# Two buffers for the input rows, smaller rings, and a weighted choice of TensorE's next work

## The diff under test

It gives the input rows of the recurrence two buffers in place of one, so the load of a unit waits for the unit two before it, and the small tensors are packed into one. The ring of query operands goes from 6 to 4 steps and that of maxima from 4 to 3. Maxima may be two steps ahead of the scores (three before), and the second bound, in columns of keys, goes from 16384 to 209860. Scores and jobs may each hold five banks of PSUM (three before). The ranking in `on_pe()` becomes a sum of worths for each kind of work, and the largest is taken. Counters of maxima and scores become one for each half of TensorE's rows, so that the halves may be taken in either order.

```diff
-Q_RING = 6
-SPAN_RING = 4
+Q_RING = 4
+X_ROWS = 2
+SPAN_RING = 3
...
-MOST = {"max": 4, "scores": 3, "job": 3}
+MOST = {"max": 4, "scores": 5, "job": 5}
...
-MAX_AHEAD = 3
-AHEAD = 32 * SPAN
+MAX_AHEAD = 2
+AHEAD = 209860
 LEAD = 1.0
-SOON, TWO, DVE_LOW, ACT_LOW, JOB_DVE = 60, 400, 1200, 400, 0
+SOON, TWO = 0, -1400
 REDUCE, EXP = 600, 480
+WORTH = {"max": 2100, "dve": 1.0, "scores": 1750, "act": 1.25, "half": 0, "pv": -150, "stay": -4300, "two":
+         100, "ring": 150, "last": -1950, "job": 600, "age": 0.052, "same": 1200, "after": -1050, "rest": 0}
...
-        op(("load_x", u), ("z.norm", u - 1))
-        op(("ln.stats", u, LN_X), ("load_x", u))
+        op(("load_x", u), ("z.norm", u - X_ROWS))
+        op(("ln.stats", u, LN_X), ("load_x", u), ("ln.norm", u - 1, LN_X))
...
+    def one_read(m, t):
+
+        s = MAXIMA[m][0]
+        read[s] = read.get(s, 0) + 1
+        last_read[s] = max(last_read.get(s, 0), t)
+        if read[s] == 2 * (MAXIMA_UPTO[s] - (MAXIMA_UPTO[s - 1] if s else 0)):
+            done(("all maxima", s), last_read[s])
...
+        if not now:
+            n = min(can, key=lambda n: can[n][0])
+            return (can[n][0], "PE", n, can[n][1])
         behind = free["DVE"] - t + REDUCE * (sum(1 for h, f in zip(holder, bank_free) if h == "max" and f == never))
         left = free["ACT"] - t + EXP * (sum(1 for h, f in zip(holder, bank_free) if h == "scores" and f == never))
-        two = "pv" in now and (ready_pv(summed + 1) <= t + TWO or scored >= summed + PROBS and not score_left[1:] or
-                               LAST_TILE[TILES[summed][0]] == summed)
-        if not now:
-            n = min(can, key=lambda n: can[n][0])
-        elif "job" in now and now["job"][1][0] in ("shift", "out"):
-            n = "job"
-        elif "max" in now and behind < DVE_LOW:
-            n = "max"
-        elif "scores" in now and left < ACT_LOW:
-            n = "scores"
-        elif division == "half":
-            if two:
-                n = "pv"
-            elif "job" in now and behind > JOB_DVE:
-                n = "job"
-            else:
-                n = next(n for n in ("scores", "max", "pv", "job") if n in now)
-        elif "pv" in now and (division == "pv" or two):
-            n = "pv"
-        elif "job" in now:
-            n = "job"
-        else:
-            n = next(n for n in ("scores", "max", "pv") if n in now)
+        worth = {}
+        if "max" in now:
+            worth["max"] = WORTH["max"] - WORTH["dve"] * behind + WORTH["half"] * (division == "half")
+        if "scores" in now:
+            worth["scores"] = WORTH["scores"] - WORTH["act"] * left + WORTH["half"] * (division == "half")
+        if "pv" in now:
+            worth["pv"] = (WORTH["pv"] + WORTH["stay"] * (division == "pv") +
+                           WORTH["two"] * (ready_pv(summed + 1) <= t + TWO) +
+                           WORTH["ring"] * (scored >= summed + PROBS) +
+                           WORTH["last"] * (LAST_TILE[TILES[summed][0]] == summed))
+        if "job" in now:
+            k = now["job"][1]
+            worth["job"] = (WORTH["job"] + WORTH["age"] * (t - ready["PE"][k]) + WORTH["same"] * (division == "full") +
+                            WORTH["after"] * (division == "pv") + WORTH["rest"] * (k[-1] == 1 and k[0] not in WHOLE) +
+                            (1e6 if k[0] in ("shift", "out") else 0))
+        n = max(worth, key=lambda n: worth[n])
         return (can[n][0], "PE", n, can[n][1])
...
-            sp.dma_start(a_x, rows(x, 0)).then_inc(x_loaded, 16)
+            sp.dma_start(a_x[0], rows(x, 0)).then_inc(x_loaded[0], 16)
...
-                    sp.wait_ge(x1_ready, u)
-                    sp.dma_start(a_x, rows(x, u)).then_inc(x_loaded, 16)
+                    if u >= X_ROWS:
+                        sp.wait_ge(x1_ready, u - X_ROWS + 1)
+                    sp.dma_start(a_x[u % X_ROWS], rows(x, u)).then_inc(x_loaded[u % X_ROWS], 16)
...
-                    act.wait_ge(scored, exps)
+                    act.wait_ge(scored[i % 2], PAIRS * tile + i // 2 + 1)
...
-                    dve.wait_ge(m_full, reduced)
+                    dve.wait_ge(m_full[half], m + 1)
```

More of the change, by code:

```diff
@@ L271, in schedule @@
     last_max = last_score = 0.0
+    read, last_read = {}, {}
     never = float("inf")
@@ L407, in schedule @@
                 bank_free[k[3]] = end
-                s = MAXIMA[k[1]][0]
-                if k[4] and k[1] + 1 == MAXIMA_UPTO[s]:
-                    done(("all maxima", s), end)
+                one_read(k[1], end)
             else:
@@ L446, in schedule @@
             last_max = max(last_max + 1, half_free[how] + PE_SEEN)
-            ready["DVE"][("reduce", maxed, how, b, not max_left)] = last_max
+            ready["DVE"][("reduce", maxed, how, b)] = last_max
             if not max_left:
@@ L509, in build @@
         shift_rows = sb("shift_rows", [SHIFT_BASE + HG * MAX_ROWS, CHUNK], F16)
[L510 to L521, removed]
+        small = sb("small", [P, 4 * 3 + 2 + 5 * UT * (6 + 2 + 3) + UT + CT * 3])
+        bound, bound_pow, bound_exp, qk_scale = small[:, 0:4], small[:, 4:8], small[:, 8:12], small[:, 12:14]
+        stats = small[:, 14:14 + 30 * UT].rearrange("p (l t v) -> p l t v", l=5, t=UT)
+        mean_var = small[:, 14 + 30 * UT:14 + 40 * UT].rearrange("p (l t v) -> p l t v", l=5, t=UT)
+        var_eps, neg_mean, rstd = (small[:, 14 + n * UT:14 + (n + 5) * UT].rearrange("p (l t) -> p l t", l=5)
+                                   for n in (40, 45, 50))
+        minus_half = small[:, 14 + 55 * UT:14 + 56 * UT]
+        h_last = small[:, 14 + 56 * UT:14 + 56 * UT + CT].rearrange("p (k a) -> p k a", a=1)
+        x_last = small[:, 14 + 56 * UT + CT:14 + 56 * UT + 3 * CT].rearrange("p (l k a) -> p l k a", l=2, a=1)
         span_max = sb("span_max", [P, SPAN_RING, TT * HG, TOKENS // SPAN])
@@ L525, in build @@
         inv_sum = sb("inv_sum", [P, 2, TT, HG])
-        rows_ = sb("rows", [P, 18 * ROW + CT])
+        rows_ = sb("rows", [P, 19 * ROW + CT])
         def tok(n):
@@ L533, in chan @@
             return rows_[:, n * ROW:(n + 1) * ROW].rearrange("p (k t) -> p k t", k=CT)
-        a_x = tok(0)
+        a_x = [tok(0), rows_[:, 18 * ROW + CT:19 * ROW + CT].rearrange("p (t d) -> p t d", t=UT)]
         a_stream = [tok(1), tok(2)]
@@ L573, in build @@
         x2_dram = nc.dram_tensor("x2_rows", (TOKENS, DIM), F32, kind="Internal").ap()
-        gates_loaded, rest_loaded, x_loaded = sem("gates_loaded"), sem("rest_loaded"), sem("x_loaded")
+        gates_loaded, rest_loaded = sem("gates_loaded"), sem("rest_loaded")
+        x_loaded = [sem(f"x_loaded{b}") for b in range(X_ROWS)]
         consts_ready, units_ready = sem("consts_ready"), sem("units_ready")
@@ L603, in build @@
         q_loaded = [sem(f"q_loaded{b}") for b in range(Q_RING)]
-        m_full, span_reduced = sem("m_full"), sem("span_reduced")
+        m_full = [sem(f"m_full{h}") for h in range(2)]
+        scored = [sem(f"scored{h}") for h in range(2)]
+        span_reduced = sem("span_reduced")
         neg_ready, part_ready, shift_ready, shift_copied = (sem(n) for n in ("neg_ready", "part_ready", "shift_ready",
@@ L607, in build @@
         shift_placed = [sem(f"shift_placed{b}") for b in range(2)]
-        scored, exp_done, masked, pv_done, pv_cleared = (sem(n) for n in ("scored", "exp_done", "masked", "pv_done",
-                                                                           "pv_cleared"))
+        exp_done, masked, pv_done, pv_cleared = (sem(n) for n in ("exp_done", "masked", "pv_done", "pv_cleared"))
         o_copied, recip_ready, attn_ready = sem("o_copied"), sem("recip_ready"), sem("attn_ready")
@@ L685, in _ @@
                     if s >= Q_RING:
-                        sp.wait_ge(scored, HG * (LAST_TILE[s - Q_RING] + 1))
+                        for half in range(2):
+                            sp.wait_ge(scored[half], PAIRS * (LAST_TILE[s - Q_RING] + 1))
                     for half in range(2):
@@ L721, in settle @@
                 pool.wait_ge(pool_step, steps[0])
-            settle(nc.gpsimd.memset(minus_half[:], -0.5))
+            settle(nc.gpsimd.memset(minus_half, -0.5))
             ready = [0]
@@ L760, in _ @@
                 settle(nc.gpsimd.memset(bound_exp[:, col:col + 1], e))
-            settle(nc.gpsimd.memset(x_last[:], 0.0))
+            settle(nc.gpsimd.memset(x_last, 0.0))
             const(nc.gpsimd.memset(v_aug[:, :, :, HD:VW], 1.0))
@@ L766, in normalize @@
                 settle(nc.gpsimd.tensor_scalar(var_eps[:, ln], mean_var[:, ln, :, 1], EPS, None, ALU.add))
-                settle(nc.gpsimd.tensor_tensor(rstd[:, ln], var_eps[:, ln], minus_half[:], ALU.pow))
+                settle(nc.gpsimd.tensor_tensor(rstd[:, ln], var_eps[:, ln], minus_half, ALU.pow))
                 for j in range(UT):
@@ L779, in _ @@
                     pool.wait_ge(bound_ready, 1)
```

(27 more changed lines are left out.)

## The computation

```python
def reference(x, ...):
    x = x + s4_block(layernorm(x))      # four gates, scan over tokens, z = x + o*h, norm, gamma, beta
    x = x + ffn(layernorm(x))           # sigmoid(xr @ W_r) * (relu(xk @ W_k)**2 @ W_v), xr/xk mix with x_prev
    x = x + attention(layernorm(x))     # causal softmax over all earlier tokens, 16 heads of 16
    x = x + ffn(layernorm(x))
    return x
```

## Baseline

| what | value |
|---|---|
| median of 3 runs | 1975.01 us (1973.81 to 1975.77) |
| profiled execution | 1972.19 us, span 1970.3 us |
| TensorE (PE) busy | 1814.6 us, 92% |
| VectorE (DVE) busy | 1580.4 us, 80% |
| ScalarE (ACT) busy | 1322.9 us, 67% |
| GpSimd (POOL) busy | 487.1 us, 25% |
| reduces of the maxima (line 1109) | 2304 x 637 ns = 1324.8 us busy |
| exponentials (line 939) | 2304 x 566 ns, 1137.9 us busy |
| pv matmuls (line 1357) | 4608, 565.5 us busy |

### One profiled run, no edit

One profiled execution on the slowest core, in us unless ns is written; L12 is line 12 of the kernel. 1 busy time (PEld: TensorE's weight loads), 2 busy tenths in 40 slices (PEclk: granted clock), 3 DMA queues, 4 the chain that ended last, 5 costly groups with the idle time before them and its releaser, 6 DMA issues.

```text
span 1970.3 us, 34268 instructions
## 1 busy us (share of the span) xinstructions
PE 1814.6 (92%) x12684; PEld 752.2 (38%) x12684; DVE 1580.4 (80%) x3150; ACT 1322.9 (67%) x2721; POOL 487.1 (25%) x796
## 2 busy tenths in 40 slices
PE   3769899999999999999999999999999999999873
PEld 2655454554434433343433333333322233222122
DVE  3346595599999999999999999999999999998001
ACT  1215367337776777777677777778788887888870
POOL 4344334544232141314311221201100011100002
PEclk7878799999999999999999999999999999999997
DMA  3030200302000200020011000020000000000000
GB/s 88 27 60 23 49 28 12 65 28 56 27 7 7 55 21 14 12 51 21 7 39 19 16 23 16 6 36 12 16 5 1 1 1 12 12 1 1 1 1 16
DMA packets 58043, 44.03 MB, mean 22 GB/s; under 512 B 8853, under 2 KB 57877, under 8 KB 57877
## 3 DMA queue, kind: packets, MB, share of 16 engines
q1 hardware_dynamic: 57876, 41.85, 9.0%
HBM read 24.52 MB, written 16.78 MB: 21 GB/s over the span
## 4 chain that ended last, share of the span: by engine, by line
PE 68%; DVE 15%; ACT 4%; issue 2%; SPq 1%; POOL 1%; DMA 1%; POOLq 0%; DVEq 0%; ACTq 0%
PE psum L1357 21%; PE psum L1304 14%; DVE span_max L1109 13%; PE psum L1336 11%; PE psum L1166 10%; PE psum L1172 8%; ACT probs L939 3%; PE psum L1160 2%; DVE rows L1077 1%; PE psum L1311 1%; PE psum L1366 1%; SPq L691 1%; POOL rows L769 0%; PE psum L1319 0%; SPq L680 0%
## 5 line engine op out<-in xcount | busy, mean ns | idle before, releaser
L1109 DVE TENSOR_REDUCE span_max<-psum 128x1 f32<-128x512 f32 (+3 forms) x2304 | 1324.8, 637 | 77.5 <-PE psum L1304 47.2
L939 ACT ACTIVATE probs<-psum 128x512 f32<-128x512 f32 (+3 forms) x2304 | 1137.9, 566 | 344.9 <-PE psum L1336 341.1
L1304 PE MATMUL psum<-k_stack,q_stack 48*128 48x512 f16 (+3 forms) x2304 | 573.5, 370 | 19.7 <-DVE span_max L1109 10.5
L1336 PE MATMUL psum<-q_stack,k_stack 50*128 50x512 f16 (+3 forms) x2304 | 546.5, 364 | 30.4 <-ACT probs L939 21.9
L1357 PE MATMUL psum<-probs,v_aug 128*17 128x512 f32 (+3 forms) x4608 | 565.5, 564 | 1.2 <-POOL probs L847 0.6
L1304 PEld LDWEIGHTS psum<-k_stack,q_stack 48*128 48x128 f16 x2304 | 157.8, 93 | 526.2 <-DVE span_max L1109 440.5
L1336 PEld LDWEIGHTS psum<-q_stack,k_stack 50*128 50x128 f16 x2304 | 160.6, 94 | 245.6 <-ACT probs L939 195.3
L847 POOL TENSOR_SCALAR_AFFINE_SELECT probs<-probs 128x512 f32<-128x512 f32 x128 | 83.0, 650 | 671.9 <-ACT probs L939 671.6
L1357 PEld LDWEIGHTS psum<-probs,v_aug 128*17 128x17 f32 x4608 | 77.8, 95 | 142.8 <-issue 104.8
L1160 PE MATMUL psum<-ident,rows 128*128 128x128 f32 x256 | 48.2, 319 | 60.2 <-POOL rows L769 59.0
L1311 PE MATMUL psum<-mask_keys,mask_rows 64*128 64x64 bf16 x1024 | 99.3, 193 | 0.0
(11 more groups left out here) (113 smaller groups left out, 1412.2 us busy)
## 6 DMA issues: line engine op xcount, KB each, us to landing
k_stack<-k_parts SPq DMA_DIRECT2D x48, 128.0 KB, 4.5
q_stack<-q_parts SPq DMA_DIRECT2D x192, 32.0 KB, 2.1
rows<-in_x SPq DMA_DIRECT2D x16, 256.0 KB, 2.6
x_rows<-rows SPq DMA_DIRECT2D x16, 256.0 KB, 2.1
rows<-x_rows SPq DMA_DIRECT2D x16, 256.0 KB, 2.6
q_parts<-rows SPq DMA_DIRECT2D x32, 128.0 KB, 2.0
k_parts<-rows SPq DMA_DIRECT2D x32, 128.0 KB, 2.0
out<-rows SPq DMA_DIRECT2D x16, 256.0 KB, 2.2
```

Source lines behind the costliest of these rows:

```text
L939: act.activation(probs[:, tile % PROBS, i, q0:], bank(b)[:, q0:], ACT.Exp, scale=SCALE / QK_SCALE).then_inc(exp_done, 1)
L1109: nc.vector.tensor_reduce(span_max[:, s % SPAN_RING, row:row + 1, k0 // SPAN:k0 // SPAN + 1], bank(b)[:, 0:k1 - k0], AX.X, ALU.max).then_i ...
L1304: ins = nc.tensor.matmul(bank(b)[:, 0:k1 - k0], q_stack[row:row + SCORE_ROWS, s % Q_RING, u, qt * P:(qt + 1) * P], k_stack[row:row + SCORE ...
L1336: nc.tensor.matmul(bank(b)[:, q0:], k_stack[row:row + STACK, g * PAIRS + u, j * P:(j + 1) * P], q_stack[row:row + STACK, s % Q_RING, u, q0 ...
```

## Timing with the edit

Run time went down by 3.5%.

The changed kernel takes 1905.58 us (1899.78 to 1907.31) against 1974.57 us: a ratio of 0.9645, 95% interval 0.9623 to 0.9667, 69 us less. The profiled execution spans 1904.9 us where the one of before spans 1970.3 us, so 65.4 us are to be found in the traces.

A forecast was written before the change was run, and what follows sets the result against it. VectorE's stream of maxima plus an unchanged tail was taken to set the end. From 1975 us, savings of 7, 18 and 4 us gave 1946; 4 us kept back for tiling changes made 1950 us, range 1915 to 1984 us.

The forecast's parts named there:

- a tail that the change leaves alone: After the last maximum: VectorE's 72.6 us wait, about 128 exponentials at 0.566 us each, was to stay unchanged.
- the banks 4 us: Maxima's waits for TensorE, 47.2 us in all: up to five score banks and deeper queues should save 4 us.
- The term of 18 us in 300:500: VectorE idles 50.4 us in 300:500; maxima running further ahead under the looser bound were to fill 18 us.
- The start, 7 us: Second row buffer loads the next unit during normalization; from waits of 8.8 us (VectorE) and 59.0 us (TensorE), 7 us saved.
- VectorE's busy time, taken as fixed: Before the last maximum, time could be won only where VectorE idles: 50.4 us in 300:500, 18.2 us in 500:800, and the start.
- More changes of tiling: On TensorE: more tiling changes were expected, since a second weighted sum in a row is discouraged; 4 us set aside.
- its strongest way to a slower time (2003 us): Tiling changes add a tenth to each 0.98 us weighted sum on full TensorE, 57 us: about 2003 us; slower had chance 0.21.

## Looking back

### Why the prediction had the direction right and the size wrong

The prediction was 1950 us, 25 us faster, with a range from 1915 us; the kernel took 1905.6 us, 69 us faster. In the traces the end comes 65.4 us earlier: 29.4 us are the tail after the last maximum, which the prediction left out, 25.1 us are idle time of VectorE that was filled before 500 us, about what it counted, and 10.9 us are VectorE's busy time up to the last maximum, which it took as fixed.

**The main cause.** TensorE's weighted choice carries the result, but only together with the five banks and the second row buffer. With the old ranking put back into the changed kernel it took 2045.8 us, 140 us more than with the worths. Neither other part gained under that ranking: the five banks alone took 2062.5 us, and the second row buffer with the smaller rings, the new bounds and the counters by half 2007.0 us, both slower than the 1974.6 us of before. The weighted choice alone took 1963.7 us. In the changed kernel the banks are worth 43 us (1948.8 us without them) and the second row buffer 46 us (1951.3 us without it). Measured one at a time in the kernel before, the parts sum to a loss, so no sum over parts taken alone gives the result.

**Why the choice decides.** While TensorE worked in halves (maxima and scores), the old ranking took scores before maxima as soon as VectorE had 1.2 us of work. With three banks for scores the maxima waited 47.2 us for TensorE, with five banks and nothing else changed 120.0 us. In the changed kernel with the old ranking put back, the scores caught up with the maxima of a step, which must be complete before it can be scored: in 20 us late in the run ScalarE was busy for 1.19 us and TensorE's granted clock was 0.51. The sum of worths lowers the worth of scores as ScalarE's backlog grows and that of maxima as VectorE's grows, and the maxima keep their lead over the scores: after the last maximum 141 exponentials remain, where the ranking with five banks leaves 128, exactly one step. The maxima also follow each other more closely: 2304 reduces of the same mean keep VectorE busy for 1324.8 us before, 1310.2 us with the choice alone and 1312.0 us in the changed kernel, but 1338.6 us when the old ranking is put back into it.

**The step that failed: "a tail that the change leaves alone".** The prediction cut the run at the last maximum, which was right, and then took the rest as fixed. It fell from 157.1 to 127.7 us, 29.4 us of the gain. It had read the 72.6 us that VectorE waits at the end as 128 exponentials, one step, at 0.566 us, and taken 0.566 us for ScalarE's own pace. But 172 exponentials were left after the last maximum, and 0.566 us was not ScalarE's own pace. It was the pace of three banks: ScalarE stood idle for 0.31 us in each tile of 2.38 us, waiting for scores that had no bank. With five banks a tile took 1.96 us. Of the 29.4 us, 11.8 us are the pace (141 exponentials by 0.084 us), and the other 17.5 us are 31 fewer exponentials left at that point (by 0.566 us), because scores went faster before it as well (ScalarE is busy for 257.85 us in 1400:1700 in place of 246.85). The prediction gave the banks 4 us, and that by the maxima's waits, which did not fall (47.2 and 48.1 us); with three banks put back into the changed kernel the tail is 180.5 us. The timeline of one tile of the tail shows the gap already in the kernel before.

**The term of 18 us in 300:500: the size came out, the mechanism did not.** VectorE's idle time there fell by 18.6 us, from 50.4 to 31.8. The prediction had put it down to the looser bound on how far maxima run ahead. But in 317:379 VectorE had done only 0.29 us of maxima because the keys that the third chunk of 512 queries needs did not exist: all 192 reduces of the first two chunks were done, and the keys were loaded at 369.05 us before and at 311.93 us after. No bound on the maxima holds there, so the agreement in size is luck. What counts is how soon the dense jobs that make the keys are done. With one row buffer in the changed kernel the keys came at 359.8 us, VectorE idled for 48.2 us in 300:500, and 46 us were lost. Early keys are not enough, though, and don't need the second buffer: with the weighted choice alone they came at 309.4 us, but VectorE worked 19.4 us less in 500:1100 than before, and the last maximum came only 8.8 us earlier.

**The start, 7 us: about that, but not at the first keys.** VectorE's idle time up to 300 us fell by 6.5 us, from 137.7 to 131.2, and with one row buffer in the changed kernel it is 140.8 us, as the prediction's reason for the second buffer would have it. But this too needs the weighted choice: with two buffers, the old ranking and three banks it is 142.5 us. The first chunk's keys were loaded at 126.82 us before and 127.21 us after, the second chunk's at 211.6 and 205.6 us. The second buffer loads the second unit's rows at 16.7 us in place of 37.8 us. VectorE's wait for input rows, one of the two waits from which the term was taken, even rose from 8.8 to 29.6 us, at no cost to the first chunk; the other, TensorE's wait for normalized rows, fell from 59.0 to 46.3 us.

**VectorE's busy time, taken as fixed: 10.9 us less.** The prediction looked for time only where VectorE idles. From 500 us to the last maximum it idles for 54.8 us in both kernels, but up to the last maximum it was busy for 1570.3 us before and for 1559.4 us after, as the reduces follow each other more closely.

**More changes of tiling: the reverse.** The prediction kept back 4 us, and its strongest way to a slower time (2003 us), for changes after each weighted sum. Weighted sums had nearly always stood alone before: 533 of the 577 stretches in column groups are one weighted sum and nothing else. It overlooked that jobs now get a bonus for following a job: in the order of the program the stretches of jobs fell from 419 to 264 and all changes of tiling from 1960 to 1667. The weighted sums kept TensorE busy for 565.5 us before and 568.2 us after. What a change costs can be read from TensorE's timeline, from one piece's start to the next one's. Before, a stretch of four transposes, and after, one of twelve:

```profile
902.58 0.66 PE L1202 MATMUL psum<-ident,rows 128*128 128x128 f32 x4
903.17 0.39 PE L1304 MATMUL psum<-k_stack,q_stack 48*128 48x512 f16 x1
```
```profile
903.86 1.53 PE L1169 MATMUL psum<-ident,rows 128*128 128x128 f32 x12 [0.21 <-DVE span_max L1118]
905.32 0.39 PE L1313 MATMUL psum<-k_stack,q_stack 48*128 48x512 f16 x1
```

Four take 0.59 us to the next stretch and twelve 1.46 us, not 1.77 us: the two stretches saved are worth 0.31 us. "Mode switching requires drain", says the Trainium skill, TensorEngine Tiling (Array Packing), section Tiling Modes, Key Properties; the trace agrees in that a change costs time, some 0.15 us here. Yet the weighted choice alone made 1688 changes and gained only 9 us, so this is time that TensorE wins, not what set the end.

**What stays open.** The smaller rings, the looser bounds, the counters by half and the packed small tensors were not run apart from each other, nor the banks of jobs apart from those of scores, nor the worths apart from the constants SOON and TWO, which were always put back with them. Why the lead that early keys give is lost again with the weighted choice alone was not followed up. Every edit also reorders the whole program, so each size above holds for its combination only.

### What to carry to other kernels

When a tail is paced by one engine, look in the timeline whether that engine is really full there: a mean duration with a small gap in each round is the pace of the buffers ahead of it, not of the engine. More buffers for one of two streams that share an in-order engine helped here only with a choice between the streams that looks at both backlogs; under the fixed ranking the favoured stream ate the lead of the other. And before calling an idle stretch a matter of priorities, find what ended it: here a load of keys, made by work of another kind.

### What the runs showed of the hardware

In the changed kernel with the old ranking put back, TensorE had for a while no scores and no weighted sums, only maxima whose banks VectorE had to empty and a few jobs. The granted clock was 0.51 over 20 us (50 matmuls, against 165 at a clock of 1.00 in the 20 us before), although the view of stretches counts TensorE as 18.34 us busy there. A nearly full TensorE in that view is thus no sign that it does much work.

Going from one tiling to another costs time even where the next work is ready. From the start of a stretch of jobs to the start of the scores or maxima behind it, matmuls of 128x256 in float32 on the whole array took a median of 1.06 us for a stretch of four, 1.93 us for eight and 2.79 us for twelve: 0.87 us for each four, and some 0.19 us for leaving the tiling.
